# First block of a graph network kernel: normalisation moved ahead of the tables, first stores on another queue, a bias loaded earlier

## The edit

In the first block VectorE now does the statistics of chunks 0 and 1 around the weights and ahead of the tables, and of chunks 2, 3 and 4, with their reciprocals and normalising, ahead of the loop over the gathered destinations. ScalarE takes the next chunk's square root after the first copy of a chunk's turned tiles instead of before it. TensorE waits for the weights only ahead of the first multiplication. ScalarE's queue loads two chunks of x, SyncE's the next three. The stores of chunks 0 and 1 go from GpSimd's queue to SyncE's, with semaphores borrowed from the fifth load of x and from the weights. The bias of a layer gets a buffer of its own, and its load is issued at the start of the edge pass, instead of in `next_nodes`.

```diff
+        def store(eng, n):
+            at = slice(n * G * P, (n + 1) * G * P)
+            eng.wait_ge(xt_out, LOTS * (n + 1))
+            eng.dma_start(T.xt_d[at, :].rearrange("(t p) f -> p t f", p=P), xt[:, n % 2, :, :]
+                          ).then_inc(xt_stored[n % 2] if n >= 2 else stored_early[n], 16)
+            eng.wait_ge(row_out, G * (n + 1))
+            eng.dma_start(T.rows_d[0][at, :].rearrange("(t p) r -> p t r", p=P), rows[:, n % 2, :, 0:ROW]
+                          ).then_inc(row_stored[n % 2] if n >= 2 else stored_early[n], 16)
...
+                stats(0)
+                inverse(0)
                 dve.wait_ge(w_loaded, 48)
                 weight_rows(dve, link, T, 0, w_in, a_in, prod)
                 done["weights"] = count[0]
-                stats(0)
-                inverse(0)
+                stats(1)
+                inverse(1)
...
                 link(dve.memset(edge[:, 1:1 + BT * (P + 1)], NEG), "edge")
-                stats(1)
-                inverse(1)
                 stats(2)
                 stats(3)
                 inverse(2)
+                inverse(3)
+                stats(4)
+                inverse(4)
 
                 dve.wait_ge(gathered, CH * 16)
...
                 link(dve.tensor_scalar(key[:, :, :], key[:, :, :], -1.0, None, ALU.add), "key")
-                inverse(3)
...
-                stats(4)
                 link(dve.tensor_copy(locb[:, :, :], locm[:, :, :]), "locb")
-                inverse(4)
                 stats(5)
...
                 for n in range(CHUNKS):        # GpSimd
...
+                    if n >= 2:
+                        store(pool, n)
...
-                pe.wait_ge(step, done["weights"])
                 for n in range(CHUNKS):
                     for k in range(LOTS):
                         turn(n, k)
+                        if n == 0 and k == 1:
+                            pe.wait_ge(step, done["weights"])
...
                     if k == 0:                 # copy_xt, ScalarE
-                        need(act, xt_stored[n % 2], 16 * (n // 2))
+                        if n in (2, 3):
+                            act.wait_ge(stored_early[n - 2], EARLY[n - 2] + 32)
+                        need(act, xt_stored[n % 2], 16 * (n // 2 - 1))
...
-                for n in range(S):
+                for n in range(2):
                     load(n)
                 root(0)
                 for n in range(CHUNKS):
-                    if n + 1 < CHUNKS:
-                        root(n + 1)
                     for k in range(LOTS):
                         copy_xt(n, k)
+                        if k == 0 and n + 1 < CHUNKS:
+                            root(n + 1)
...
                 sp.dma_start(last[:, :], dst_last[None, :].to_broadcast([P, GROUPS])).then_inc(loaded, 16)
+                for n in range(2, S):
+                    sp.dma_start(xs[:, n, :, :], x[n * G * P:(n + 1) * G * P, :].rearrange("(t p) f -> p t f", p=P)
+                                 ).then_inc(x_in[n], 16)
...
+                sp.wait_ge(x_in[4], 16)
+                store(sp, 0)
+                store(sp, 1)
                 sp.wait_ge(step, done["key"])
...
+            if l + 1 < LAYERS:                 # edge_pass, SyncE
+                sp.dma_start(S.bias[:, :], bias[l:l + 1, :].to_broadcast([P, FEAT])).then_inc(S.next.loaded, 16)
             steps(sp, NG, IDX, step, tail=NG - SETS + IDX - LAG)
...
-        b_sb = free[:, at:at + FEAT]
+        b_sb = S.bias[:, :]
...
-                sp.dma_start(b_sb[:, :], bias[l:l + 1, :].to_broadcast([P, FEAT])).then_inc(N.loaded, 16)
```

More of the change, by code:

```diff
@@ L221, in prologue @@
         row_stored = [sem(f"row_stored{u}") for u in range(2)]
+        stored_early, EARLY = [x_in[4], w_loaded], [16, 48]
         T.tab_stored, T.tab_flagged = stored, flagged
@@ L363, in _ @@
                 for n in range(CHUNKS):
[L364 to L367, removed]
+                    if n >= 2:
+                        store(pool, n)
                     pool.wait_ge(row_out, G * (n + 1))
-                    pool.dma_start(T.rows_d[0][at, :].rearrange("(t p) r -> p t r", p=P), rows[:, n % 2, :, 0:ROW]
-                                   ).then_inc(row_stored[n % 2], 16)
                     pool.tensor_copy(T.er[:, n * G:(n + 1) * G, :], rows[:, n % 2, :, ROW:EXT]).then_inc(er_out, 1)
                 for u in range(2):
-                    pool.wait_ge(xt_stored[u], 16 * slot_total(CHUNKS, u, 2))
-                    pool.wait_ge(row_stored[u], 16 * slot_total(CHUNKS, u, 2))
+                    pool.wait_ge(xt_stored[u], 16 * (slot_total(CHUNKS, u, 2) - 1))
+                    pool.wait_ge(row_stored[u], 16 * (slot_total(CHUNKS, u, 2) - 1))
             @block.tensor
@@ L448, in copy_rows @@
                     if k == 0:
-                        need(act, row_stored[n % 2], 16 * (n // 2))
+                        need(act, row_stored[n % 2], 16 * (n // 2 - 1))
                         need(act, er_out, n - 1)
@@ L1183, in __init__ @@
         self.xt = sb("m_xt", [P, FEAT])
+        self.bias = sb("m_bias", [P, FEAT])
         self.kv = sb("m_kv", [P, 2 * HALF])
@@ L1285, in next_nodes @@
         at += 4 * FC * P
-        b_sb = free[:, at:at + FEAT]
-        den = free[:, at + FEAT:at + FEAT + G * HEADS]
-        tmp = free[:, at + FEAT + G * HEADS:at + FEAT + (G + NT) * HEADS].rearrange("p (t h) -> p t h", h=HEADS)
+        b_sb = S.bias[:, :]
+        den = free[:, at:at + G * HEADS]
+        tmp = free[:, at + G * HEADS:at + (G + NT) * HEADS].rearrange("p (t h) -> p t h", h=HEADS)
         z = free[:, 0:2 * G * FEAT].rearrange("p (u t f) -> p u t f", u=2, f=FEAT)
```

## The program it belongs to

```python
xn = _layernorm(x, axis=-1)                    # x: (6250, 256) f32
x = x + _L0_gnn_ref(xn, src, dst, W, al, ar, b) + _L0_mix_ref(xn[None], Wqkv, Wout, bout)[0]
x = x + _L0_ffn_ref(_layernorm(x, axis=-1)[None], router_w, w1, b1, w2, b2)[0]

def _gat_layer(x, W, al, ar, b, src, dst, apply_act):   # 3 times, 206,250 edges sorted by dst
    h = (x @ W).reshape(N_NODES, HEADS, HEAD_DIM)       # 8 heads of 32
    el = jnp.einsum('nhd,hd->nh', h, al)
    er = jnp.einsum('nhd,hd->nh', h, ar)
    e = jax.nn.leaky_relu(el[src] + er[dst], negative_slope=0.2)
    ex = jnp.exp(e - segment_max(e, dst)[dst])
    a = ex / segment_sum(ex, dst)[dst]
    out = segment_sum(h[src] * a[:, :, None], dst) + b.reshape(1, HEADS, HEAD_DIM)
    out = out.reshape(N_NODES, FEATURES)
    return leaky_relu(out, 0.01) if apply_act else out
```

## Baseline

| | before |
|---|---|
| time, median of 3 (lowest to highest) | 6964.34 us (6961.81 to 6970.6) |
| the profiled execution's own time | 6962.18 us |
| its span | 6960.5 us |
| busy in the span: PE, DVE, ACT, POOL | 70%, 71%, 51%, 70% |
| first edge pass's first gather starts (POOL L603) | 109.93 us |
| last copy of rows of the first block ends (ACT L453) | 102.03 us |

### Profiler output for the unedited kernel

How to read it: one execution, slowest core, us unless ns; L and a number is a source line. 1 busy time by engine, 2 the same in 40 slices (tenths; PEclk the granted TensorE clock), 3 DMA queues, 4 the chain that set the end, 5 groups by cost and what they waited for, 6 DMA issues and landing times. The chain is left out here.

```text
span 6960.5 us, 125793 instructions
## 1 busy us (share of the span) xinstructions
PE 4890.4 (70%) x22528; PEld 3539.8 (51%) x22529; DVE 4967.2 (71%) x11921; ACT 3582.6 (51%) x9083; POOL 4872.3 (70%) x5109
## 2 busy tenths in 40 slices
PE   5777777777766677777777766677766777666475
PEld 3555555555545455555555545455545555444464
DVE  6777777777776677777777777667776776777734
ACT  4555556555544555555555554444444444444422
POOL 3777777777773777777777775677777777777542
PEclk8878777777788787878778788888878787887587
DMA  7555555555553555555555554555555555554335
GB/s 212 159 157 161 158 158 159 159 159 158 156 157 112 159 159 160 160 154 160 155 160 159 157 156 115 153 151 150 150 149 152 148 153 151 149 146 138 125 117 185
DMA packets 613032, 1068.08 MB, mean 153 GB/s; under 512 B 201770, under 2 KB 402710, under 8 KB 612634
## 3 DMA queue, kind: packets, MB, share of 16 engines
q0 software_dynamic: 246464, 697.34, 36.6%
q1 hardware_dynamic: 315306, 320.19, 14.8%
q10 hardware_dynamic: 50992, 48.10, 2.1%
HBM read 935.93 MB, written 129.10 MB: 153 GB/s over the span
## 5 line engine op out<-in xcount | busy, mean ns | idle before, releaser
L603 POOL DMA_INDIRECT g_rows<-rows_d,idx x4848 | 4603.4, 950 | 1558.9 <-issue 1440.2
L1110 PE MATMUL sum_ps<-weighted,hot 128*128 128x264 f32 x10848 | 3577.6, 478 | 6.7 <-DVE weighted L827 3.6
L1110 PEld LDWEIGHTS sum_ps<-weighted,hot 128*128 128x128 f32 x10848 | 2395.1, 236 | 484.3 <-issue 88.6
L959 ACT ACTIVATE square<-row,neg_loc 128x128 f32<-128x128 f32 x5424 | 1722.2, 388 | 152.1 <-ACT hot L962 25.3
L827 DVE TENSOR_TENSOR weighted<-g_rows,ex_ps 128x1024 f32<-128x1024 f32 x1356 | 1620.5, 1216 | 168.6 <-ACT ex_ps L975 168.6
L1073 PE MATMUL turn_ps<-ident,e 128*128 128x128 f32 x339 | 132.9, 392 | 1504.7 <-DVE e L761 1504.7
L962 ACT ACTIVATE hot<-square,one 128x512 f32<-128x512 f32 x1356 | 978.9, 722 | 151.4 <-ACT square L959 1.4
L968 ACT ACTIVATE resc<-ex_ps 128x8 f32<-128x8 f32 x339 | 60.1, 177 | 1662.4 <-PE ex_ps L1093 1662.4
L1073 PEld LDWEIGHTS turn_ps<-ident,e 128*128 128x128 f32 x339 | 55.0, 162 | 1680.2 <-issue 994.4
L845 DVE TENSOR_TENSOR acc<-acc,sum_ps 128x264 f32 x1356 | 575.8, 425 | 330.3 <-issue 281.8
L755 DVE TENSOR_TENSOR pre<-g_rows,er_ps 128x32 f32<-128x32 f32 x1356 | 207.7, 206 | 546.3 <-POOLq L587 307.2
(11 more groups left out here) (272 smaller groups left out, 5401.5 us busy)
## 6 DMA issues: line engine op xcount, KB each, us to landing
loc_row<-loc_d SPq DMA_DIRECT2D x339, 512.0 KB
g_rows<-rows_d,idx POOLq DMA_INDIRECT x4848
slots_d<-blank SPq DMA_DIRECT2D x226, 258.0 KB
flags<-flag_d SPq DMA_DIRECT2D x2712, 8.1 KB
m_xt<-xt_d ACTq DMA_DIRECT2D x147, 128.0 KB
x_slots<-slots_d SPq DMA_DIRECT2D x56, 258.0 KB, 2.8
rows_d<-g_rows SPq DMA_DIRECT2D x14, 924.0 KB, 4.2
c_y<-homes_d SPq DMA_DIRECT2D x14, 896.0 KB, 11.5
```

Of the source, the lines that this page charges most:

```text
L603: pool.indirect_dma_start(S.rows[:, at, :], None, T.rows_d[l], bass.IndirectOffsetOnAxis(ap=T.idx[:, u, k * LOT + j:k * LOT + j + 1].bitca ...
L959: nc.scalar.activation(S.square[:, j, :], T.row[:, :], ACT.Square, bias=at).then_inc(S.squared, 1)
L1110: i = nc.tensor.matmul(S.sum_ps[v % SUMS][:, 0:ROW], S.hot[:, u, t, :], S.weighted[:, u, t, :], start=(t % BT == 0), stop=(t % BT == BT - 1))
```

## Timing with the edit

Run time stayed within half a per cent, up by 0.21%.

| | before | after |
|---|---|---|
| time, median (lowest to highest) | 6964.34 us (6958.72 to 6974.12, 11 runs) | 6978.85 us (6973.4 to 6986.69, 11 runs) |
| ratio, 95% interval | | 1.0021 (1.0012 to 1.0031) |
| the profiled execution's own time | 6962.18 us | 6986.69 us |
| its span | 6960.5 us | 6985.0 us |
| first gather of the edge pass starts | 109.93 us | 130.92 us |

What follows compares the result with a forecast made beforehand. The late destinations and chunk 5 behind them were taken to set the end of the first block, some 109 of 6960 us. 6964.3 + 8 (first block) - 6 (bias) = 6966 us, range 6953 to 6979.

Steps and rivals of the forecast that it cites:

- first block: Up to the edge pass, some 109 of 6960 us: would end about 8 us later, its earlier start lost.
- the bias: Start of the two blocks between passes: VectorE's two waits for the bias, 7.1 us, would give back 6 us.
- the rival: First block: stores of chunks 0 and 1 behind SyncE's table writes delay two copies by 6 us each; slower, chance 0.12.
- the forecast's own cause: First block, VectorE: chunk 4's reciprocal ahead of the destinations makes them start near 55.5 us, against 45.59.
- The head start: First block, ScalarE: root of chunk 1 at about 20.5 instead of 31.19 us, the chain some 10.5 us earlier.
- The step that failed: First block, ScalarE: roots of chunks 1 and 4 stay 32.1 us apart, putting chunk 4's root near 52.5 us.
- From the destinations to chunk 5's reciprocal: First block, VectorE: this stretch shrinks from 28.5 to 26.5 us, putting chunk 5's reciprocal at 82 us, 8 us later.

## Afterwards

### Why the prediction was right in its mechanism and short in its sum

The forecast was 6966 us, no change that counts, from a first block 8 us longer and 6 us given back by the bias. Measured were 6978.85 us, ratio 1.0021 (1.0012 to 1.0031): slower. That is 0.15 us inside the range of 6953 to 6979 us, which is luck: the first block grew by 21.0 us, not 8. The number is the one given for the rival (stores held behind SyncE's table writes, 6978 to 6984 us), and the forecast's own cause and the rival's acted together.

Four names are used below. The root of a chunk is ScalarE's square root for it; the destinations are VectorE's loop over the gathered destinations, from which the tables start; the words are three tables of one-word entries that SyncE writes to DRAM; the first gather ends the first block.

**Main cause: chunk 3's reciprocal and chunk 4's statistics, reciprocal and normalising stand ahead of the destinations.** (Chunk 2's work and chunk 3's statistics stood there before.) VectorE takes its work in the order written, and the root that chunk 4 waits for comes from ScalarE only after the first copy of chunk 3. So the tables, which had run beside the chunks, now hang on them. This order alone, put into the kernel before, moved the first gather from 109.93 to 122.23 us, by 12.3 us, and the time by a ratio of 1.0011 (1.0001 to 1.0020). Taken out of the changed kernel alone it brought the first gather from 130.92 to 119.36, and, where the stores were back on GpSimd's queue, from 126.57 to 113.79: 11.6 and 12.8 us. It is about 12 of the 21 us in all three. The pieces were moved together; what chunk 4's alone cost was not measured.

The chain, in us of each kernel's first block; the last column is the changed kernel with the words written late:

| | before | order alone | after | after, words late |
|---|---|---|---|---|
| root of chunk 1 | 31.19 | 30.92 | 21.10 | 20.88 |
| first copy of chunk 2 | 50.66 | 50.69 | 57.45 | 42.36 |
| root of chunk 4 | 63.33 | 60.57 | 69.56 | 52.58 |
| destinations start | 45.59 | 63.59 | 72.61 | 55.63 |
| reciprocal of chunk 5 | 74.06 | 86.95 | 96.08 | 79.09 |
| first gather | 109.93 | 122.23 | 130.92 | 122.29 |

- *The head start* was put at 10.5 us, and the root of chunk 1 came 10.1 us earlier. Right.
- *The bias* was put at 6 us, and VectorE's waits for it fell from 7.1 to 1.1 us. The stretches that hold them, from the last sum of a pass to the first gather of the next, became 4.6 us shorter together (148.65 to 144.10). The six kernels that load the bias early, the changed one among them, took 141.7 to 144.4 us there; the one with the order alone, which loads it late, took 147.5. So the term was right in kind and 1.4 us too large. First block and bias together, 21.0 - 4.6 = 16.4 us, agree with the 14.5 us measured within the interval.
- *The step that failed* is that the roots of chunks 1 and 4 stay 32.1 us apart when the chain starts earlier. They came 69.56 - 21.10 = 48.5 us apart, because the first copy of chunk 2 waited 18.84 us for the stores of chunk 0. This is 16.4 us of error. With the words late that wait was 3.97 us, the root of chunk 4 came at 52.58 and the destinations at 55.63, where 52.5 and 55.5 had been forecast, and the last copy of rows ended 7.7 us later than before (109.68 against 102.03), where 8 had been forecast for the end of the block. The rest of the chain was thus rightly seen. (That kernel's first gather came at 122.29 all the same, because the words, written late, ran beside the flags: VectorE waited 20.8 us for them.)
- *From the destinations to chunk 5's reciprocal* 26.5 us were assumed; it was 96.08 - 72.61 = 23.5 us. The three pieces that left this stretch had taken about 6.7 us of it in the kernel before, not 2. The wait for the key to be loaded back did not go either; it grew from 0.90 to 2.59 us. This error made the forecast too slow by 3 us, and so hid part of the one above.
- *The rival named*, stores behind SyncE's table writes, 6 us for each of two copies, is what happened in kind but not in detail. One copy was held, by 18.84 us. With the stores of chunks 0 and 1 back on GpSimd's queue and all else as changed the first gather came only 4.4 us earlier (126.57), and chunk 0's store of turned tiles took 20 us where such stores had taken about 6. With the stores left on SyncE's queue but issued ahead of the wait for the words, the copy of chunk 2 came at 59.52, later than in the change. So neither the queue nor the wait in SyncE's program accounts for the late landing by itself: what does is that the stores were moved, by the head start, into the stretch in which the words are written. The kernel before issued chunk 0's first store at 41.10 us, shortly before the words were done (43.48).

Of the 21.0 us, about 12 are thus the order and 4.4 to 5.6 SyncE's queue (the first gather fell from 130.92 to 126.57 with the change's order, and from 119.36 to 113.79 with the old one), and with both undone 3.9 us stay. Those 3.9 us arise at the end of the block: with both undone the last copy of rows ended at 102.35 us, 0.3 us later than before, but the last store of rows then took 8.5 us to land instead of 4.9. With only the order undone it took 8.3 us, too, so on the chain of chunks the order costs 15 to 16 us in the changed kernel, and a slower last store took some 3.5 us of its removal back. What slowed that store was not tested; writes of flags and chains were issued up to 100 us there, and up to 92.7 us before. Nor was ScalarE's later square root, or the loading of x from SyncE's queue, undone in any kernel.

The kernel with both undone still has the head start, and loses it in a wait of 14.53 us for the store of chunk 0. That the words cause the late landing is shown by the kernel that writes them late. Each first gather is of one profile; the root of chunk 1, which no run meant to move in the changed kernel, lies at 20.88 to 21.10 us in all of them.

### What to carry to other kernels

When work is moved ahead in the order of one engine, ask which engine it waits for and how far down that engine's program the answer stands; here a few us of normalising pulled a whole chain of tables behind three chunks of another engine. A head start is worth no more than what the next wait leaves of it: look at what the transfers are doing in the stretch into which the work moves. Here a store that moved ahead into a stretch of single-word writes was not rescued by another queue: it took 20 us from GpSimd's and 24 us from SyncE's.

### What the runs showed of the hardware that was not expected

Three writes of 512 words of 4 bytes each, 6 KB in all, issued from 28.77 us, kept SyncE waiting until 47.91, and the stores beside them were slowed. With the same stores issued at the same times on the same queue, all transfers together moved 62 GB/s from 34 to 42 us beside the words, and 361 GB/s with the words written later. A store of 896 KB took 20 us from GpSimd's queue and 24 to 25 us from SyncE's in that stretch; with the words gone from it, it took 9 to 10 us, and at the least, elsewhere in the block, 4.7 us. The gather of the destinations shares the stretch: it took 11.4 us at the median in the changed kernel and 6.9 us with the words late. In the kernel before it took 12.0 us, and the transfers from 34 to 42 us moved 49 GB/s. That looks like a slow gather; that the words slowed it there, too, is likely but was not run.

That another queue helped so little agrees with the Trainium skill, "DMA: Bandwidth & Descriptors", section "Issuing engines are not separate DMA queues", by which transfers run on the same 16 DMA engines and interleave whichever engine starts them. The runs agree in kind: issued near 31 us beside the words, the store was late from either queue, landing after 20 us from GpSimd's and after 24 us from SyncE's.
